# The end of the maxima pass shared between VectorE and GpSimd

**Profiler page.** One profiled execution on the slowest core, in us unless ns is written; L12 is line 12 of the kernel. 1 busy time (PEld: TensorE's weight loads), 2 busy tenths in 40 slices (PEclk: granted clock), 3 DMA queues, 4 the chain that ended last, 5 costly groups with the idle time before them and its releaser, 6 DMA issues. The chain is left out here.

```text
span 3571.7 us, 116306 instructions
## 1 busy us (share of the span) xinstructions
PE 3511.5 (98%) x44204; PEld 1713.4 (48%) x44204; DVE 3171.5 (89%) x3872; ACT 2593.0 (73%) x4817; POOL 617.8 (17%) x907
## 2 busy tenths in 40 slices
PE   9999999999999999999999999999999979999998
PEld 5524444444444444444444444444444436777776
DVE  7989999999999999999999999999999938888887
ACT  5638888888888888888888888888888863333443
POOL 0000000000000000000000000000000007777776
PEclk9969999999999999999999999999999989999999
DMA  7821112020202011111112020202020011111110
GB/s 211 212 48 23 33 16 39 8 42 6 42 9 39 16 33 20 27 24 23 30 17 37 11 42 6 42 5 42 11 38 6 5 29 38 40 41 43 40 40 22
DMA packets 214304, 129.96 MB, mean 36 GB/s; under 512 B 153196, under 2 KB 206084, under 8 KB 210844
## 3 DMA queue, kind: packets, MB, share of 16 engines
q1 hardware_dynamic: 213926, 123.95, 16.0%
HBM read 81.43 MB, written 42.47 MB: 35 GB/s over the span
## 5 line engine op out<-in xcount | busy, mean ns | idle before, releaser
L707 ACT ACTIVATE probs<-ring 128x512 f32<-128x512 f32 x4096 | 2229.5, 598 | 498.8 <-PE ring L588 440.5
L717 DVE TENSOR_REDUCE slot_max<-max_bank 128x1 f32<-128x1024 f32 x2048 | 2397.9, 1215 | 191.2 <-PE max_bank L588 190.8
L588 PE MATMUL ring<-q_stack,k_stack 104*32 104x512 bf16 x16384 | 1440.1, 379 | 10.5 <-ACT probs L707 5.9
L588 PE MATMUL max_bank<-k_stack,q_stack 102*32 102x512 bf16 x16384 | 1274.0, 384 | 12.5 <-DVE slot_max L717 4.6
L612 PE MATMUL pv_bank<-probs,v_step 128*32 128x512 f32 x8192 | 1065.2, 592 | 0.2 <-ACT probs L707 0.2
L588 PEld LDWEIGHTS max_bank<-k_stack,q_stack 102*32 102x32 bf16 x16384 | 446.6, 97 | 700.7 <-issue 274.0
L588 PEld LDWEIGHTS ring<-q_stack,k_stack 104*32 104x32 bf16 x16384 | 460.0, 95 | 664.0 <-ACT probs L707 299.4
L556 POOL TENSOR_TENSOR v_step<-ones 128x64 f32<-128x64 f32 x64 | 19.8, 309 | 2464.7 <-PE pv_bank L612 2464.6
L612 PEld LDWEIGHTS pv_bank<-probs,v_step 128*32 128x32 f32 x8192 | 262.8, 110 | 196.5 <-ACT probs L707 1.1
L949 PE MATMUL gu_bank<-gate_up_T,xqT 128*128 128x352 f32 x1024 | 328.1, 464 | 1.6 <-ACT xqT L1041 1.6
L949 PEld LDWEIGHTS gu_bank<-gate_up_T,xqT 128*128 128x128 f32 x1024 | 185.2, 190 | 97.8 <-ACT xqT L1041 13.8
(11 more groups left out here) (94 smaller groups left out, 1895.4 us busy)
## 6 DMA issues: line engine op xcount, KB each, us to landing
k_stack<-k_parts SPq DMA_DIRECT2D x96, 256.0 KB
q_stack<-q_parts SPq DMA_DIRECT2D x90, 256.0 KB
q_parts<-parts_q SPq DMA_DIRECT2D x64, 192.0 KB, 3.2
k_parts<-parts_k SPq DMA_DIRECT2D x64, 192.0 KB, 3.4
xT<-in_xT SPq DMA_DIRECT2D x16, 512.0 KB, 3.9
context<-ctxn SPq DMA_DIRECT2D x256, 32.0 KB, 2.5
ctx_in<-context SPq DMA_DIRECT2D x64, 128.0 KB, 2.1
x_in<-in_x SPq DMA_DIRECT2D x64, 128.0 KB, 2.1
```

The costliest lines, as they stand in the source:

```text
L588: mm = nc.tensor.matmul(out[32 * s:32 * s + 32, cols:cols + QC], lhs[0:rows, at + 32 * s:at + 32 * s + 32], rhs[0:rows, rhs_at:rhs_at + QC ...
L707: nc.scalar.activation(probs[:, t % (2 * HG), :], ring[RING_AT["score", t] % 3][:], ACT.Exp).then_inc(exped, 1)
L717: nc.vector.tensor_reduce(smax[:, n:n + 1], mbank[n % 2][:], axis=AX.X, op=ALU.max).then_inc(mslot, 1)
```

**Old kernel.**

| what | value |
| --- | --- |
| median of three runs | 3573.74 us (3571.3 to 3574.21) |
| the profiled execution | 3573.75 us, span 3571.7 us, mean granted clock 0.988 |
| PE busy | 3511.5 us, 98% |
| DVE busy | 3171.5 us, 89% |
| ACT busy | 2593.0 us, 73% |
| POOL busy | 617.8 us, 17% |
| L717 slot reduction on DVE, x2048 | 1215 ns each; DVE idle before it 191.2 us |
| L588 maxima matmuls on PE, x16384 | 384 ns each |
| L556 multiply of ones on POOL, 128x64 f32, x64 | 309 ns each |
| L724 combine and negate on DVE, x64 | 186 ns each, first at 223.3 us, last at 2869.9 us |

**Reference program.**

```python
q, k, v = split_heads(x @ Wq + bq), split_heads(x @ Wk + bk), split_heads(x @ Wv + bv)
scores = jnp.einsum('bhqd,bhkd->bhqk', q, k) * scale + bias[None]
attn = jax.nn.softmax(scores, axis=-1)          # needs the maximum of each query's row
ctx = jnp.einsum('bhqk,bhkd->bhqd', attn, v)
```

**Change tried.** The pass of a step now ends with group 11 of the step before it: `MAX_GROUPS` is 12, so `EARLY` is 8. The columns of the slots go to two buffers in turn. The split into two parts moves from VectorE to GpSimd, where the first part is a multiplication with ones. VectorE reduces the first slot of the next pass between the combination and the transposition. In GpSimd's order the split of a step's maxima stands after that step's values are copied and the context of two steps earlier is normalised.

```diff
-MAX_GROUPS = 13
+MAX_GROUPS = 12
 EARLY = PER_GROUP * (KT - MAX_GROUPS)
...
-        smax = sb("slot_max", [P, SLOTS])
+        smax = sb("slot_max", [P, 2, SLOTS])
...
+                def split_max(step):
+                    by_head = negm[:].rearrange("p t h -> p h t")
+                    pool.wait_ge(m_neg, step + 1)
+                    if not (isinstance(step, int) and step == 0):
+                        pool.wait_ge(m_turned, step)
+                    nc.gpsimd.tensor_tensor(mparts[:, 0], by_head, ones[:, 0:HG, :, 0], ALU.mult).then_inc(m_hi, 1)
+                    pool.wait_ge(m_hi, step + 1)
+                    nc.gpsimd.tensor_tensor(mparts[:, 1], by_head, mparts[:, 0], ALU.subtract).then_inc(m_lo, 1)
...
                 with pool.Fori(2, LAST + 1) as it:
                     for j in range(2):
                         pool.wait_ge(pv, KT * (2 * it + j - 1))
                         copy(it, j)
                         normalise(2 * it + j - 2, False)
+                        split_max(2 * it + j)
...
-                def reduce_slot(slots, n):
+                def reduce_slot(slots, n, par):
                     dve.wait_ge(mscore, slots + (n + 1))
-                    nc.vector.tensor_reduce(smax[:, n:n + 1], mbank[n % 2][:], axis=AX.X, op=ALU.max).then_inc(mslot, 1)
+                    nc.vector.tensor_reduce(smax[:, par, n:n + 1], mbank[n % 2][:], axis=AX.X, op=ALU.max).then_inc(mslot, 1)
...
-                    by_head = negm[:].rearrange("p t h -> p h t")
-                    dve.wait_ge(m_neg, step + 1)
-                    if not (isinstance(step, int) and step == 0):
-                        dve.wait_ge(m_turned, step)
-                    nc.vector.tensor_copy(mparts[:, 0], by_head).then_inc(m_hi, 1)
-                    dve.wait_ge(m_hi, step + 1)
-                    nc.vector.tensor_tensor(mparts[:, 1], by_head, mparts[:, 0], ALU.subtract).then_inc(m_lo, 1)
+                def turn_max(step):
                     if not (isinstance(step, int) and step == 0):
                         dve.wait_ge(m_stored, 16 * step)
                     dve.wait_ge(m_lo, step + 1)
                     nc.vector.transpose(mrows[:], mparts[:].rearrange("p a h t -> p (a h t)")).then_inc(m_turned, 1)
...
-                    finish_max(slots, step + 1)
-                    if not (isinstance(it, int) and it == LAST):
+                    finish_max(slots, step + 1, 1 - j)
+                    if isinstance(it, int) and it == LAST:
+                        turn_max(step + 1)
+                    else:
                         for n in range(EARLY):
-                            reduce_slot(slots + SLOTS, n)
+                            reduce_slot(slots + SLOTS, n, j)
+                            if n == 0:
+                                turn_max(step + 1)
```

More of the change, by code:

```diff
@@ L567, in normalise @@
                                             ALU.mult).then_inc(ctx_norm, 1)
+                def split_max(step):
[6 more added lines that the diff above has]
+                    nc.gpsimd.tensor_tensor(mparts[:, 1], by_head, mparts[:, 0], ALU.subtract).then_inc(m_lo, 1)
+                split_max(0)
                 for j in range(2):
                     copy(0, j)
+                split_max(1)
                 for j in range(2):
@@ L574, in _ @@
                     normalise(j, j == 0)
+                    split_max(2 + j)
                 with pool.Fori(2, LAST + 1) as it:
@@ L714, in _, with finish_max @@
             def _(dve):
-                def reduce_slot(slots, n):
+                def reduce_slot(slots, n, par):
                     dve.wait_ge(mscore, slots + (n + 1))
-                    nc.vector.tensor_reduce(smax[:, n:n + 1], mbank[n % 2][:], axis=AX.X, op=ALU.max).then_inc(mslot, 1)
-                def finish_max(slots, step):
+                    nc.vector.tensor_reduce(smax[:, par, n:n + 1], mbank[n % 2][:], axis=AX.X, op=ALU.max).then_inc(mslot, 1)
+                def finish_max(slots, step, par):
                     dve.wait_ge(mslot, slots + SLOTS)
@@ L723, in finish_max @@
                         dve.wait_ge(m_lo, step)
-                    nc.vector.tensor_reduce(negm[:].rearrange("p t h -> p (t h)"), smax[:].rearrange("p (n a) -> p n a", a=2),
+                    nc.vector.tensor_reduce(negm[:].rearrange("p t h -> p (t h)"), smax[:, par].rearrange("p (n a) -> p n a", a=2),
                                             axis=AX.X, op=ALU.max, negate=True).then_inc(m_neg, 1)
-                    by_head = negm[:].rearrange("p t h -> p h t")
-                    dve.wait_ge(m_neg, step + 1)
-                    if not (isinstance(step, int) and step == 0):
-                        dve.wait_ge(m_turned, step)
-                    nc.vector.tensor_copy(mparts[:, 0], by_head).then_inc(m_hi, 1)
-                    dve.wait_ge(m_hi, step + 1)
-                    nc.vector.tensor_tensor(mparts[:, 1], by_head, mparts[:, 0], ALU.subtract).then_inc(m_lo, 1)
+                def turn_max(step):
                     if not (isinstance(step, int) and step == 0):
@@ L749, in _ @@
                 for n in range(SLOTS):
-                    reduce_slot(0, n)
-                finish_max(0, 0)
+                    reduce_slot(0, n, 0)
+                finish_max(0, 0, 0)
+                turn_max(0)
                 for n in range(EARLY):
-                    reduce_slot(SLOTS, n)
+                    reduce_slot(SLOTS, n, 1)
                 at = EARLY + PER_GROUP
@@ L770, in step_body @@
                             invert(step - 1)
-                        reduce_slot(slots, n)
-                    finish_max(slots, step + 1)
-                    if not (isinstance(it, int) and it == LAST):
+                        reduce_slot(slots, n, 1 - j)
+                    finish_max(slots, step + 1, 1 - j)
+                    if isinstance(it, int) and it == LAST:
+                        turn_max(step + 1)
+                    else:
                         for n in range(EARLY):
-                            reduce_slot(slots + SLOTS, n)
+                            reduce_slot(slots + SLOTS, n, j)
+                            if n == 0:
+                                turn_max(step + 1)
                     dve.get_value_cache().nocache = False
```

**Effect.** Run time went down by 0.52%.

| | before | after |
| --- | --- | --- |
| median | 3573.52 us (3571.3 to 3574.21) | 3553.95 us (3552.61 to 3556.67) |
| ratio of the two, 95% interval | | 0.9948 (0.9934 to 0.9962) |
| profiled execution, its span | 3573.75, 3571.7 us | 3552.61, 3550.8 us |
| PE busy | 3511.5 us | 3496.8 us |
| DVE busy | 3171.5 us | 3150.0 us |

The kernel is 19.6 us, 0.5%, faster. The mean step is worked out from the first and the last combination: 223.3 and 2869.9 us before, 224.4 and 2849.0 us after. A group's length is taken from the start of one group's value matmuls to the start of the next; a group without a stall takes 2.60 us.

What follows compares the result with a forecast made beforehand. The prediction took TensorE to bound the attention stage, with a stall once a step at the end of a maxima pass. Its terms summed as 3573.7 - 21 + 2.4 - 0.3 = 3555 us, range 3549 to 3565 us.

Steps and rivals of the forecast that it cites:

- TensorE sets the pace, 2.60 us a group: Attention stage: TensorE bounds it at 2.60 us per group of keys; VectorE's two slot reductions fill 2.36 us of that.
- Where the gain comes from, 62 x 0.34 = 21 us: End of each maxima pass: TensorE's stall of 0.34 us per step goes in 62 steps, saving 21 us.
- About 0.4 us of lateness is absorbed by the two banks: At a pass's end, two banks of maxima absorb about 0.4 us: VectorE 0.75 us late cost TensorE 0.34 us.
- VectorE late by 0.1 us and then 0.3 us: Pass's end after the change: VectorE about 0.1 us late, 0.3 us after the transposition, which should cost nothing.
- GpSimd's chain of at most 1.1 us fits in one slot of 1.2 us: Pass's end: GpSimd's two operations with three handovers take at most 1.1 us, within VectorE's slot of 1.2 us.
- The way to a slower kernel, VectorE waiting for GpSimd: At the transposition: GpSimd takes over 2 us, VectorE stands about 1 us per step, 3592 us; chance of slower 0.04.
- Two more slots ahead of the first scores, +2.4 us: Before the first scores, where VectorE sets the pace: two more slots add 2.4 us.
- The last pass gives back 0.3 us: In the last pass of maxima: some 0.3 us is given back.
- The sum, 3555 us: Whole kernel: 3573.7 - 21 + 2.4 - 0.3 = 3555 us; chance of faster by over 0.2% was 0.88.

**Why the prediction was right.**

The main cause, outright: before the change VectorE did four short operations in a row, each waiting for the one before, at the end of every pass of maxima. VectorE in the kernel before:

```profile
1020.46 0.19 DVE L724 TENSOR_REDUCE neg_max<-slot_max 128x16 f32<-128x32 f32 x1
1020.76 0.18 DVE L730 CAST max_parts<-neg_max 128x16 bf16<-128x16 f32 x1
1020.98 0.18 DVE L732 TENSOR_TENSOR max_parts<-neg_max,max_parts 128x16 bf16<-128x16 f32 x1
1021.20 0.21 DVE L736 STREAM_TRANSPOSE max_rows<-max_parts 128x32 bf16<-128x32 bf16 x1
```

Its next slot reduction then began 0.76 us late (1021.33 us against 1017.97 + 2.60), and TensorE stood still for a bank of maxima. Its weight loads for the next maxima show the wait:

```profile
1022.57 0.12 PEld L588 LDWEIGHTS max_bank<-k_stack,q_stack 102*32 102x32 bf16 x8 [0.58 <-DVE slot_max L717]
...
1023.70 0.12 PEld L588 LDWEIGHTS max_bank<-k_stack,q_stack 102*32 102x32 bf16 x8 [0.58 <-DVE slot_max L717]
```

One group a step took 2.94 us in place of 2.60, and 62 such groups were 21.1 us over. The change lets the next pass's first slot run between these operations; then the next two slots begin 0.0 and 0.12 us late, and those groups take 2.60 us. The time fell by 19.6 us.

- **TensorE sets the pace, 2.60 us a group.** Right: with the stalls gone the steps take 41.66 us, and 16 x 2.60 is 41.6. The Trainium skill, "VectorE: DVE Perf Modes", section on the TRN2 errata, gives 215 ns for a matmul with 512 columns. The trace agrees, at a granted clock of 1.00: four such matmuls, side by side in strips of TensorE, make a set, and the next set starts 0.22 us later. A group has 8 sets of scores and maxima and its value matmuls, which take 0.86 us: 8 x 0.22 + 0.86 = 2.6.
- **Where the gain comes from, 62 x 0.34 = 21 us.** Right in place and size: 21.1 us, read from all groups of the trace.
- **About 0.4 us of lateness is absorbed by the two banks.** Right, and now with four points: 0.83 us late cost 0.41 us (GpSimd splits, no slot in between), 0.76 us cost 0.35 us (before), 0.55 us cost 0.14 us (slot in between, split on VectorE), 0.12 us cost nothing (the change). Where there is a loss, it is the lateness less 0.41 to 0.42 us.
- **VectorE late by 0.1 us and then 0.3 us.** Too high: 0.0 and 0.12 us. A slot's reduction needs nothing of the combination, so the two are issued without a gap and the combination fits into the 0.24 us of slack; the same holds for the transposition, whose operands are long there. The wait and the gaps that the four operations had in a row came from each needing the result of the one before.
- **GpSimd's chain of at most 1.1 us fits in one slot of 1.2 us.** Right, and shorter: from the end of the combination (1015.96) to the end of the split (1016.56) it took 0.60 us, two operations of 0.23 us with handovers of under 0.1 us each, where 0.15 us was reckoned. The Trainium skill, "GPSIMD Engine Reference", section 1, names contention for SBUF with VectorE where VectorE runs a 2-port mode or reads two SBUF inputs. VectorE reduced from PSUM meanwhile, and that reduction took 1.23 us, as the slots that had no GpSimd operation beside them: nothing of it shows here.
- **The way to a slower kernel, VectorE waiting for GpSimd.** It needs GpSimd to take more than a slot's time, and it took half of one. With the slot in between taken away VectorE did wait for it, 0.63 us a step, and the kernel took 3577.41 us.
- **Two more slots ahead of the first scores, +2.4 us.** Right where it was put and wrong in the sum: from the first combination to the first scores the change took 2.6 us more. But with the shift alone the kernel took 3572.26 us, with a ratio of 0.9996 (0.9987 to 1.0006), and the change without the shift took 3554.10 us against 3553.95 with it. The shift also shortens the stand of TensorE where its loop comes round, by 2 to 4 us in all, and 0.6 to 0.7 us come back since fewer matmuls run at the lower clock. The forecast had neither term.
- **The last pass gives back 0.3 us.** Right: one more group goes without maxima, and takes 2.24 us in place of 2.60.
- **The sum, 3555 us.** The main term is right for its reason. That the sum came within 1.1 us of the median, 3553.95 us, is in part luck: the terms that it lacked are up to 4 us each and nearly cancel, as the accounts below show.

How the gain divides depends on the order. From the shift alone (3572.26 us), the slot in between took off 11.4 us (3560.87), and GpSimd on top of it 6.9 us (3553.95). To the shift alone, GpSimd without the slot in between added 5.2 us (3577.41). With the three operations spread over three slots, all on VectorE, the kernel took 3552.29 us: GpSimd isn't needed for the gain.

The accounts for the two profiled executions, whose spans differ by 20.9 us: the passes' ends gave 20.9 us (21.1, less 0.2 that they still are over 2.60), the loop's turns and its exit 3.7 us, the stretch from the first scores to the first value matmuls 0.8 us, one more group without maxima 0.4 us; against it 2.6 us ahead of the first scores and 1.1 us before that. Behind attention the profiled execution after was 2.2 us shorter (658.8 us against 661.0; the five experiments had 660.3 to 661.3). The granted clock was at its lower level for 20.0 us of that part and for 32.6 us before the change; no run shows that the change has to do with it. That makes 24.3 us; the other 3.4 us are spread over some 920 other groups of the kernel after. A handful of them take 2.66 to 2.72 us, the rest are longer by less than 0.01 us in the mean, and this was not traced further.

**What to carry to other kernels.**

Where one engine feeds another through two buffers, reckon for each item how late it begins against the pace of the other, subtract what the buffers absorb, and only what is left is lost. Short operations that depend on each other cost little if an independent item that is due stands between them, because their waits then run beside work; moving them to an idle engine without that makes the first engine wait for it (+5.2 us here in place of -18.3, both against the kernel with the shift alone). Before paying for a second engine, try the order on the first one.

**What the runs showed that was not expected.**

The place where the pass ends in the step changed how long TensorE stood at a turn of its loop: 0.77 us put down to "issue" with 13 groups and hardly any with 12, though the instructions around the turn are of the same kinds. Over the six turns that was 4.4 to 5.7 us against 0.5 to 1.4 us. A constant that shifts work within a loop body can thus move the time by some us with no dependency changed.

The cost of a later start depended on the clock. TensorE was still at its lower level when the first scores began, with sets of matmuls 0.43 us apart in place of 0.22, and the level rose at 233.9 to 236.8 us in all seven kernels, whether the scores had begun at 229.6 or at 233.3 us. From the first scores to the first value matmuls it took 5.91 us where 4.9 us of it were at the lower level (GpSimd splits, no slot in between) and 4.77 us where 2.2 us were (split on VectorE). So a start 2.4 us later, with the shift, cost 0.6 to 0.7 us less than that.

An operation of VectorE that waits for the one right before it starts about 0.03 us behind its end at least (cast at 1017.16 to 1017.32, subtraction at 1017.35), while one that doesn't wait starts 0.08 us before the end of its forerunner's row (combination 1015.77 to 1015.96, slot at 1015.88): about 0.1 us for each such dependence.
